# Transformer layer on 8 cores, down projection: which of seven Strassen products a pass ends with, and a limit on block loads under way

## The chip, the cores and the metric

The kernel is one program on the 8 cores of one Trainium2 chip (two dies, cores 0 to 3 and 4 to 7), each with its own eighth of the tokens. The metric is the time on the device in microseconds (us) of the slowest core. Engines are called by the profile's names: PE (TensorE), PEld (its weight loads), DVE (VectorE), ACT (ScalarE), POOL (GpSimd) and SP (SyncE, which here only issues DMAs; its rows, and those of other engines' queues, have a q). Unless another core is named, rows are of core 5, the slowest of the profiled execution.

## The reference, cut to what matters

```python
x = x + attention(layernorm(x))
h = layernorm(x)
gate = silu(qlinear(h, wq_gate, s_gate))
up = qlinear(h, wq_up, s_up)
x = x + qlinear(gate * up, wq_down, s_down)   # the down projection

def qlinear(x, wq, scale):
    W = (wq.astype(float32) - 128.0) * scale[:, None]
    return einsum('bsd,hd->bsh', x, W)
```

x is 4 x 2048 x 2048 in float32, the hidden size is 5632, the weights are integers from 0 to 255 held as int32. Each core makes 1024 rows of the output, 2048 columns wide.

## The kernel before, in words

Attention and the gate and up products come first and are not touched. The down projection, the last stage, computes for each core a 1024 x 2048 result from 1024 x 5632 gated values (`guA`, `guB`, in SBUF) and the weights `w_d`. It runs in two halves `s` = 0, 1 of 1024 output columns. In a half the result is four quarters of 512 rows x 512 columns each, held as four tiles `r` = 0..3 of 128 rows: `c11` (residual index `i` = 0), `c12` (1), `c21` (2) and `c22` (3). A half is computed with Winograd's form of Strassen's algorithm: seven products `k` = 0..6, called passes here, instead of eight.

A pass is 88 matmuls of 128x512: 22 chunks of the shared dimension, in six groups `j` (`DGRP`: five groups of four chunks, one of two), each for four PSUM banks, one for each row tile `r`. The stationary operand is either taken from `guA`/`guB` or is a sum that DVE makes into one of five `ga` tiles (`stationary`, L1505, operation A in the order below). The moving operand is a tile of `w_d` (`wd`, `e_wd` in the profile): a block ("11", "12", "22" or "21") loaded by POOL with a DMA that turns int32 into bf16 (L666), centred by ACT (minus 128, L1192), and for most passes combined with another block by DVE, in place (`moved`, L1601, operation B). There are 15 `wd` places for groups of four chunks and three for groups of two; the order in which places become free is `RELEASED`, and the table `BEFORE` names for each later load the tile whose place it takes. The last products of a pass, with the group `j` = 5, are ordered by bank, so that the four banks end one after another.

At the end of each bank DVE takes it over (`drain`, operation D) or ACT does (`keep_p2`, `keep_p3`, `keep_p1`). In each half passes 0 to 4 give the sums from which the quarters are put together; pass 5 then is the product P7, added to `c11` alone (L1628), and pass 6 is P4, which belongs to two quarters: DVE scales it from PSUM into `c22`'s tile (L1631), whose own output has left by then, and adds it to `c21` (L1634) and to `c11` (L1636). In between each quarter is multiplied with `s_down` (`scale`, L1650, operation C) and the residual, read back from DRAM into one of four `rsl` tiles, is added (`add_residual`, L1659, operation R). DVE does all this in the order that `down_order` writes out by hand for A, B, D, C and R.

SP issues the residual loads (L559), four tiles ahead, and the outputs, strictly in its own order: `c22` and `c12` as their residual is added (L583, L586), `c21` and `c11` after the last drain of a half (`finished`, L565 and L568). It waits for all output DMAs at the end. A place of PSUM is free for the next pass but one when the drain of the pass that used it is done (`bank_free` in `tensor`); bank `r` of pass 0 of the second half waits for pass 5 of the first.

```python
PMOVE = ("11", "11", "12", "11", "22", "21", "11")   # moving block of pass k
PSTAT = {...}                                        # passes whose stationary operand is a sum
        for r in range(4):      # the end of down_order's loop over s
            D(s, 5, r)
            C(s, 0, r)
            if s:
                R(s, 0, r)
        if s == 0:
            for r in range(4):
                A(1, 0, r)
                R(0, 0, r)
```

Of the kernel before, what the change touches and what calls it, by code (L numbers as in the profile page):

```python
# [33 lines left out]
RELEASED = ("12", "22", "21", "11")  # L34
# [146 lines left out]
def q_bank(n):  # L181
# [16 lines left out]
         4: ((0, 0), (1, 0), "add"), 5: ((1, 0), (1, 1), "sub")}  # L198
PMOVE = ("11", "11", "12", "11", "22", "21", "11")
# [4 lines left out]
def down_order(A, B, D, C, R):  # L204
# [3 lines left out]
    for s in range(2):  # L208
# [39 lines left out]
        B(s, 5, 0)  # L248
        R(s, 2, 3)
        for j in range(1, 4):  # L250
            A(s, 4, j)
            B(s, 5, j)
# [3 lines left out]
        B(s, 5, 4)  # L256
        A(s, 4, 5)
        B(s, 5, 5)
        A(s, 5, 0)
        for r in range(4):  # L260
            C(s, 3, r)
            R(s, 3, r)
            A(s, 5, r + 1)
        for r in range(4):
            D(s, 4, r)
        A(s, 5, 5)
        for r in range(4):
            B(s, 6, r)
            C(s, 1, r)
            if s:  # L270
                R(s, 1, r)
        B(s, 6, 4)
        B(s, 6, 5)
        for r in range(4):
            D(s, 5, r)
            C(s, 0, r)
            if s:
                R(s, 0, r)
        if s == 0:
            for r in range(4):  # L280
                A(1, 0, r)
                R(0, 0, r)
# [51 lines left out]
def build():  # L334
# [97 lines left out]
    def bankb(b):  # L432
# [39 lines left out]
    p6_done, p3_done, p1_done, p5_done, p7_done = sems(  # L472
        nc, "p6_done", "p3_done", "p1_done", "p5_done", "p7_done")
    scaled, res_done, p4_scaled, o21_done, o11_done = sems(
        nc, "scaled", "res_done", "p4_scaled", "o21_done", "o11_done")
# [18 lines left out]
    def sync(y):  # L494
# [66 lines left out]
        def finished(s):  # L561

            for r in range(4):
                y.wait_ge(o21_done, 4 * s + r + 1)
                y.dma_start(dout[place(s, 2, r)[0], place(s, 2, r)[1]],  # L565
                            c21[r].ap()).then_inc(o21_out[r], 16)
                y.wait_ge(o11_done, 4 * s + r + 1)
                y.dma_start(dout[place(s, 0, r)[0], place(s, 0, r)[1]],  # L568
                            c11[r].ap()).then_inc(o11_out[r], 16)

# [17 lines left out]
        finished(1)  # L588
# [6 lines left out]
    def gpsimd(q):  # L595
# [46 lines left out]
        for s, b, j in LOADS:  # L642
            g = (s, b, j)
            if g in BEFORE:
# [4 lines left out]
                elif b0 == "22":  # L649
                    product_end(7 * s0 + 4, j0)  # L650
                    q.wait_ge(sum_done, SUMS["B", s0, 5, j0])
                elif b0 == "21":
                    product_end(7 * s0 + 5, j0)
                    q.wait_ge(sum_done, SUMS["B", s0, 6, j0])
# [8 lines left out]
            elif b == "22" and j == 4:  # L663
                q.wait_ge(gu_done, 2 * HCN)
# [1102 lines left out]
```

## Time and profile before

| | us |
|---|---|
| median of 3 runs (lowest, highest) | 1346.55 (1346.25, 1348.36) |
| the profiled execution, its own time | 1348.53 |
| its span, slowest core (5) | 1347.0 |
| spans of the 8 cores | 1340.4 to 1347.0 |
| PE busy, share of the span | 1307.3 (97%) |
| DVE busy | 989.4 (73%) |
| ACT busy | 691.9 (51%) |
| down projection's matmuls on core 5, first start to last end | 1070.5 to 1336.6 |

The profiled execution took 1.98 us more than the median of the runs, and 1.5 us of its own time lie outside its span. Its spans and instructions are read against 1347.0 and 1348.53; a difference found there is then taken from the median.

### The profile page before, as it was taken

Reading aid. Unit: us, or ns where it says so; the run is one execution under the profiler, and the core shown is the slowest. Engines: PE = TensorE matmul, PEld = TensorE weight load, DVE = VectorE, ACT = ScalarE, POOL = GpSimd, SP = SyncE. Lnnn points to the kernel's source line nnn. Section 1 sums busy time; section 2 is a strip of 40 time slices with the busy share of each in tenths; the row PEclk is TensorE's granted clock in tenths of the full one; section 3 lists DMA queues with packets and bytes.
Section 4 is the critical chain, followed back from the end, with each engine's and each line's share of the span. In section 5 each row is a group of like instructions: output and inputs, shape, how many; then the busy total and the mean of one; then the engine's idle time right before and its main releaser. Section 6 shows DMA issues by size and latency. Waiting matters only on the chain.

```text
span 1347.0 us, 22834 instructions; the slowest of 8 cores (1340.4 to 1347.0 us)
## 1 busy us (share of the span) xinstructions
PE 1307.3 (97%) x7360; PEld 648.5 (48%) x7360; DVE 989.4 (73%) x1649; ACT 691.9 (51%) x766; POOL 126.7 (9%) x212
## 2 busy tenths in 40 slices
PE   2999999999999999999999999999999999999996
PEld 2455466666664444444444444444444444444443
DVE  5478667777774456878778787787877859877886
ACT  5576177777774343555545545455544654243400
POOL 1000011211111000000000000000000200110000
PEclk9999999999999999999999999999999999999998
DMA  8972134333208632644455445544455896797625
GB/s 220 231 240 50 18 61 75 70 64 64 48 2 169 207 125 94 126 83 80 90 94 94 79 81 93 95 89 79 84 95 94 137 168 118 115 193 185 118 82 106
DMA packets 41587, 145.31 MB, mean 108 GB/s; under 512 B 5120, under 2 KB 5248, under 8 KB 37504
## 3 DMA queue, kind: packets, MB, share of 16 engines
q0 software_dynamic: 25344, 90.19, 38.5%
q1 hardware_dynamic: 16128, 53.66, 13.5%
q8 instruction: 63, 1.03, 0.3%
q14 instruction: 52, 0.43, 0.1%
HBM read 217.23 MB, written 16.78 MB: 174 GB/s over the span
## 4 chain that ended last, share of the span: by engine, by line
PE 95%; DMA 2%; DVE 1%; ACT 1%; issue 1%; SPq 0%; DVEq 0%; ACTq 0%; POOLq 0%
PE ps L916 39%; PE ps L1013 19%; PE ps L753 8%; PE ps L868 8%; PE ps L814 5%; PE ps L786 4%; PE ps L715 4%; PE ps L702 4%; DMA a_xst<-x_kv 1%; PE ps L678 1%; DMA a_wv<-w_v 1%; PE ps L768 1%; PE ps L883 1%; PE ps L825 0%; ACT a_PT L1116 0%
## 5 line engine op out<-in xcount | busy, mean ns | idle before, releaser
L916 PE MATMUL ps<-c_x2T,d_ws 128*128 128x512 bf16 x1376 | 311.2, 379 | 0.0
L916 PE MATMUL ps<-d_xs,d_ws 128*128 128x512 bf16 x1024 | 235.0, 379 | 0.0
L1127 ACT ACTIVATE d_ws<-d_ws,s_zpv 128x2048 bf16<-128x2048 bf16 x86 | 167.2, 1992 | 112.1 <-DMA d_ws<-w_gu 112.0
L916 PEld LDWEIGHTS ps<-c_x2T,d_ws 128*128 128x128 bf16 x1376 | 134.5, 98 | 161.9
L1116 ACT ACTIVATE a_PT<-ps,s_nbq 128x1024 bf16<-128x1024 f32 (+1 forms) x192 | 169.1, 902 | 45.9 <-PE ps L786 26.3
L1013 PE MATMUL ps<-e_wd,e_ga 128*128 128x512 bf16 x880 | 190.6, 379 | 0.0
L916 PEld LDWEIGHTS ps<-d_xs,d_ws 128*128 128x128 bf16 x1024 | 100.1, 98 | 120.7
L1439 DVE TENSOR_TENSOR d_ws<-d_ws 128x1024 bf16<-128x1024 bf16 x215 | 134.8, 684 | 19.1 <-ACT d_ws L1127 19.1
L1013 PEld LDWEIGHTS ps<-e_wd,e_ga 128*128 128x128 bf16 x880 | 86.2, 98 | 103.8
L753 PE MATMUL ps<-a_xlT,a_wq 128*128 128x512 bf16 x512 | 134.8, 379 | 0.6 <-DVE s_qmx L1327 0.5
L1192 ACT ACTIVATE e_wd<-e_wd,s_zpv 128x2048 bf16<-128x2048 bf16 (+1 forms) x48 | 87.2, 1861 | 65.7 <-DMA e_wd<-w_d 65.7
L1154 ACT ACTIVATE d_gsil<-d_cs,s_sgt 128x512 f32<-128x512 f32 x88 | 60.9, 715 | 103.8 <-DVE d_cs L1552 79.9
L868 PE MATMUL ps<-a_wo,a_oT 128*128 128x512 bf16 x512 | 112.0, 379 | 0.0
L633 POOL DMA_DIRECT2D d_ws<-w_gu x86 | 45.4, 533 | 583.9 <-PE ps L916 405.9
L814 PE MATMUL ps<-a_VT,a_PT 128*128 128x129 bf16 x1152 | 96.8, 220 | 1.0 <-DVE a_PT L1364 0.9
L786 PE MATMUL ps<-a_qT,a_KT 128*128 128x512 bf16 (+3 forms) x384 | 93.7, 326 | 2.0 <-ACT a_PT L1116 1.8
L814 PEld LDWEIGHTS ps<-a_VT,a_PT 128*128 128x128 bf16 x1152 | 77.7, 98 | 32.9 <-issue 13.4
L1601 DVE TENSOR_TENSOR e_wd<-e_wd,e_wd 128x2048 bf16<-128x2048 bf16 (+1 forms) x60 | 67.2, 1128 | 18.8 <-ACT e_wd L1192 18.8
L868 PEld LDWEIGHTS ps<-a_wo,a_oT 128*128 128x128 bf16 x512 | 49.7, 98 | 58.5 <-issue 0.2
L1166 ACT COPY d_cs<-ps 128x512 f32<-128x512 f32 x88 | 48.7, 577 | 33.5 <-PE ps L916 24.9
L1555 DVE TENSOR_TENSOR d_cs<-d_cs,ps 128x512 f32<-128x512 f32 x44 | 30.2, 687 | 46.2 <-PE ps L916 46.0
L1505 DVE TENSOR_TENSOR e_ga<-e_guA 128x2048 bf16<-128x2048 bf16 x40 | 48.6, 1221 | 17.7 <-PE ps L1013 17.7
(112 smaller groups left out, 1497.4 us busy)
## 6 DMA issues: line engine op xcount, KB each, us to landing
d_ws<-w_gu POOLq DMA_DIRECT2D x86, 512.0 KB, 8.2
e_wd<-w_d POOLq DMA_DIRECT2D x40, 512.0 KB, 13.4
a_xst<-x_kv SPq DMA_DIRECT2D x15, 1024.0 KB, 10.3
a_wq<-w_q POOLq DMA_DIRECT2D x16, 512.0 KB, 6.6
a_wo<-w_o POOLq DMA_DIRECT2D x16, 512.0 KB, 8.5
c_xo<-x_kv SPq DMA_DIRECT2D x8, 1024.0 KB, 7.6
r_buf<-c_rt SPq DMA_DIRECT2D x8, 1024.0 KB, 5.0
e_rsl<-r_buf SPq DMA_DIRECT2D x32, 256.0 KB, 9.2
```

The costliest lines, as they stand in the source:

```text
L753: mm = e.matmul(bank(q_bank(n)), wq[h % 3].ap()[:, mc * 128:(mc + 1) * 128], xlT[c].ap()[:, mc * 512:(mc + 1) * 512], start=(mc == 0), sto ...
L786: mm = e.matmul(bank(2 * (U % 2) + j)[:, c0:512], KT.ap()[:, g * T + j * 1024 + kp * 128: g * T + j * 1024 + (kp + 1) * 128], qT[h % 2].ap ...
L814: mm = e.matmul(bank(b)[:, place * VW:(place + 1) * VW], PT[U % 4].ap()[:, j * 512 + i * 128:j * 512 + (i + 1) * 128], VT.ap()[:, v0:v0 + VW],
L868: mm = e.matmul(bank(n % 6), oT.ap()[:, h * 1024 + k * 128:h * 1024 + (k + 1) * 128], wo[h].ap()[:, p * 512:(p + 1) * 512], start=(h == 0) ...
L916: mm = e.matmul(bank(m_bank(q, k)), weights(q, w0 + c * 128, 128), moving[k](c), start=(c == 0), stop=(c == 7))
L1013: return e.matmul(bank(DBANK[(7 * s + k) % 2][r]), left, right, start=(j == 0 and p == 0), stop=(j == NB - 1 and p == DGRP[j] - 1))
L1116: s.activation(PT[U % 4].ap().rearrange("p (j q) -> p j q", j=2)[:, :, c0:512], bank(2 * (U % 2), 2).rearrange("p (j q) -> p j q", j=2)[:, ...
L1127: s.activation(half, half, AF.Identity, bias=zpv.ap()).then_inc(wz_done, 1)
L1154: s.activation(gsil[i].ap(), cs[i].ap(), AF.Silu, scale=sgt.ap()[:, 2 * p + row:2 * p + row + 1]).then_inc(silu_done, 1)
L1192: s.activation(wd[i].ap(), wd[i].ap(), AF.Identity, bias=zpv.ap()).then_inc(cz_done, 1)
L1439: v.tensor_tensor(weights(q, dst), weights(q, one), weights(q, two), op).then_inc(ws_done, 1)
L1601: v.tensor_tensor(piece(dst), piece(one), piece(two), op).then_inc(sum_done, 1)
```

## The change

Passes 5 and 6 change places. Pass 5 is now P4, which goes into `c21` and `c11`, and pass 6 is P7, which goes into `c11` alone. The moving operand of P7 (B(s, 6, j)) is still made first, since it frees block "22"; that of P4 (B(s, 5, j)) is made from it a pass earlier than before. The sums of the stationary operand of P7 (A(s, 6, j)) are made during pass 5, the last of them, with `j` = 5, when the first group of pass 6 has ended. `c11` gets its scale and its residual before both products and then takes two scaled additions. SP sends `c21` a pass earlier, before the residual additions of `c12` in the second half. Places are freed in the order "12", "22", "11", "21". Besides, POOL waits, before each load that takes over a place, until the load before the previous one has landed.

```diff
-RELEASED = ("12", "22", "21", "11")
+RELEASED = ("12", "22", "11", "21")
...
-         4: ((0, 0), (1, 0), "add"), 5: ((1, 0), (1, 1), "sub")}
-PMOVE = ("11", "11", "12", "11", "22", "21", "11")
+         4: ((0, 0), (1, 0), "add"), 6: ((1, 0), (1, 1), "sub")}
+PMOVE = ("11", "11", "12", "11", "22", "11", "21")
...
         A(s, 4, 5)
-        B(s, 5, 5)
-        A(s, 5, 0)
+        B(s, 6, 5)
         for r in range(4):
+            B(s, 5, r)
             C(s, 3, r)
             R(s, 3, r)
-            A(s, 5, r + 1)
+        B(s, 5, 4)
+        B(s, 5, 5)
+        A(s, 6, 0)
         for r in range(4):
             D(s, 4, r)
-        A(s, 5, 5)
+            C(s, 0, r)
+            A(s, 6, r + 1)
         for r in range(4):
-            B(s, 6, r)
             C(s, 1, r)
-            if s:
+            R(s, 0, r)
+        for r in range(3):
+            D(s, 5, r)
+        A(s, 6, 5)
+        D(s, 5, 3)
+        if s:
+            for r in range(4):
                 R(s, 1, r)
-        B(s, 6, 4)
-        B(s, 6, 5)
-        for r in range(4):
-            D(s, 5, r)
-            C(s, 0, r)
-            if s:
-                R(s, 0, r)
         if s == 0:
             for r in range(4):
                 A(1, 0, r)
-                R(0, 0, r)
...
             if m == 12:
-                finished(0)
-                y.wait_ge(p4_scaled, 4)
+                for p in range(4):
+                    y.wait_ge(o21_done, p + 1)
+                    y.dma_start(dout[place(0, 2, p)[0], place(0, 2, p)[1]],
+                                c21[p].ap()).then_inc(o21_out[p], 16)
+                for p in range(4):
+                    y.wait_ge(o11_done, p + 1)
+                    y.dma_start(dout[place(0, 0, p)[0], place(0, 0, p)[1]],
+                                c11[p].ap()).then_inc(o11_out[p], 16)
+                y.wait_ge(p7_scaled, 4)
                 scales(1)
+            elif (s, i, r) == (1, 1, 0):
+                for p in range(4):
+                    y.wait_ge(o21_done, 4 + p + 1)
+                    y.dma_start(dout[place(1, 2, p)[0], place(1, 2, p)[1]],
+                                c21[p].ap()).then_inc(o21_out[p], 16)
...
-        finished(1)
+        for r in range(4):
+            y.wait_ge(o11_done, 4 + r + 1)
+            y.dma_start(dout[place(1, 0, r)[0], place(1, 0, r)[1]],
+                        c11[r].ap()).then_inc(o11_out[r], 16)
...
+            if g in BEFORE:
+                g0 = LOADS[LOADS.index(g) - 2]
+                q.wait_ge(wd_in[PLACES[g0]], 16 * FILLS[g0])
             n = DGRP[j] * 512
             q.dma_start(wd[PLACES[g]].ap(),
...
             if k == 0 and s:
-                e.wait_ge(p7_done, 4 * (s - 1) + r + 1)
+                e.wait_ge(p4_scaled, 4 * (s - 1) + r + 1)
...
             elif k == 1 and s:
-                e.wait_ge(p4_scaled, 4 * (s - 1) + r + 1)
+                e.wait_ge(p7_scaled, 4 * (s - 1) + r + 1)
...
             elif k == 5:
-                v.wait_ge(p5_done, 8 * s + 2 * r + 2)
-                v.tensor_tensor(c11[r].ap(), b, c11[r].ap(), ALU.add).then_inc(p7_done, 1)
-            else:
                 v.wait_ge(o22_out[r], 16 * (s + 1))
                 v.tensor_tensor(c22[r].ap(), b, sdb.ap()[:, 0:512], ALU.mult).then_inc(p4_scaled, 1)
                 v.wait_ge(p4_scaled, m)
                 v.wait_ge(res_done, ADDS[(s, 2, r)])
                 v.tensor_tensor(c21[r].ap(), c21[r].ap(), c22[r].ap(), ALU.add).then_inc(o21_done, 1)
                 v.wait_ge(res_done, ADDS[(s, 0, r)])
+                v.tensor_tensor(c11[r].ap(), c11[r].ap(), c22[r].ap(), ALU.add).then_inc(p4_done, 1)
+            else:
+                v.wait_ge(p4_done, m)
+                v.wait_ge(o21_done, m)
+                v.tensor_tensor(c22[r].ap(), b, sdb.ap()[:, 0:512], ALU.mult).then_inc(p7_scaled, 1)
+                v.wait_ge(p7_scaled, m)
                 v.tensor_tensor(c11[r].ap(), c11[r].ap(), c22[r].ap(), ALU.add).then_inc(o11_done, 1)
```

The order of the built program shows this at two places. In its names `e_c210` to `e_c213` are the four tiles of `c21`, `e_c110` to `e_c113` those of `c11`, `e_c120` on those of `c12`, `e_c220` on those of `c22`; the number behind the underscore is a buffer's.

First SP at the end of the kernel, before:

```order
L586 DMA out<-e_c123_172 128x512
L565 DMA out<-e_c210_161 128x512
L568 DMA out<-e_c110_173 128x512
L565 DMA out<-e_c211_162 128x512
L568 DMA out<-e_c111_174 128x512
L565 DMA out<-e_c212_163 128x512
L568 DMA out<-e_c112_175 128x512
L565 DMA out<-e_c213_164 128x512
L568 DMA out<-e_c113_176 128x512
```

and with the change:

```order
L559 DMA e_rsl3_159<-r_buf 128x512
L579 DMA out<-e_c210_161 128x512
L579 DMA out<-e_c211_162 128x512
L579 DMA out<-e_c212_163 128x512
L579 DMA out<-e_c213_164 128x512
L588 DMA out<-e_c120_169 128x512
L588 DMA out<-e_c121_170 128x512
L588 DMA out<-e_c122_171 128x512
L588 DMA out<-e_c123_172 128x512
L592 DMA out<-e_c110_173 128x512
L592 DMA out<-e_c111_174 128x512
L592 DMA out<-e_c112_175 128x512
L592 DMA out<-e_c113_176 128x512
```

The four outputs of `c21` have moved ahead of those of `c12`, so only the four of `c11` are left for the end, where there were eight.

Then DVE between the halves, with the first half's last residual addition to `c11`, the drains, and the stationary sums of the second half's pass 0. Before:

```order
L1505 TENSOR_TENSOR e_ga0_151<-e_guA_131 128x2048
L1659 TENSOR_TENSOR e_c110_173<-e_c110_173,e_rsl0_156 128x512
L1505 TENSOR_TENSOR e_ga1_152<-e_guA_131 128x2048
L1659 TENSOR_TENSOR e_c111_174<-e_c111_174,e_rsl1_157 128x512
L1505 TENSOR_TENSOR e_ga2_153<-e_guA_131 128x2048
L1659 TENSOR_TENSOR e_c112_175<-e_c112_175,e_rsl2_158 128x512
L1505 TENSOR_TENSOR e_ga3_154<-e_guA_131 128x2048
L1659 TENSOR_TENSOR e_c113_176<-e_c113_176,e_rsl3_159 128x512
L1505 TENSOR_TENSOR e_ga4_155<-e_guB_132 128x2048
L1631 TENSOR_TENSOR e_c220_165<-ps,e_sdb_160 128x512
```

and with the change:

```order
L1669 TENSOR_TENSOR e_c113_176<-e_c113_176,e_rsl3_159 128x512
L1635 TENSOR_TENSOR e_c220_165<-ps,e_sdb_160 128x512
L1638 TENSOR_TENSOR e_c210_161<-e_c210_161,e_c220_165 128x512
L1640 TENSOR_TENSOR e_c110_173<-e_c110_173,e_c220_165 128x512
...
L1512 TENSOR_TENSOR e_ga4_155<-e_guB_132 128x1024
L1635 TENSOR_TENSOR e_c223_168<-ps,e_sdb_160 128x512
L1638 TENSOR_TENSOR e_c213_164<-e_c213_164,e_c223_168 128x512
L1640 TENSOR_TENSOR e_c113_176<-e_c113_176,e_c223_168 128x512
L1512 TENSOR_TENSOR e_ga0_151<-e_guA_131 128x2048
```

The residual additions and twelve instructions of drains (three for each row tile) now stand ahead of the sum into `e_ga0`, the first operand of the second half; before, that sum stood ahead of the residual additions, and the three-instruction drains came after it.

## Rows read from the trace of the kernel before

**Rows 1.** Spans and mean granted clock of cores 0, 2 and 5

```profile
core 0: 1343.0 us, clock 0.999
...
core 2: 1346.7 us, clock 0.998
...
core 5: 1347.0 us, clock 0.997
```

**Rows 2.** Busy time by stretch: us, PE, PEld, DVE, ACT, POOL, clock, DMA share, GB/s

```profile
1130.00:1336.58 206.58, 206.58 (x958) 93.44 (x955) 168.65 (x209) 61.04 (x46) 12.67 (x24) 1.00 0.65 132
```

**Rows 3.** Timeline of the last 3 us of work: start, us, engine, line, operation

```profile
1335.12 1.46 PE L1013 MATMUL ps<-e_wd,e_guB 128*128 128x512 bf16 x6
...
1336.76 0.69 DVE L1631 TENSOR_TENSOR e_c<-ps,e_sdb 128x512 f32<-128x512 f32 x1
...
1337.62 0.69 DVE L1634 TENSOR_TENSOR e_c<-e_c,e_c 128x512 f32<-128x512 f32 x1 [0.17 <-DVE e_c L1631]
1338.23 0.69 DVE L1636 TENSOR_TENSOR e_c<-e_c,e_c 128x512 f32<-128x512 f32 x1
1338.39 0.33 SPq L565 DMA_DIRECT2D out<-e_c  x1
1339.01 0.33 SPq L568 DMA_DIRECT2D out<-e_c  x1
```

**Rows 4.** Busy time by stretch, from the last drain to the end

```profile
1336.70:1347.00 10.30, 0.00 (x0) 0.00 (x0) 2.04 (x4) 0.00 (x0) 0.00 (x0) 0.63 0.91 150
```

**Rows 5.** Timeline of core 2, its last two DMA issues

```profile
1339.87 0.33 SPq L565 DMA_DIRECT2D out<-e_c  x1
1340.49 0.33 SPq L568 DMA_DIRECT2D out<-e_c  x1
```

**Rows 6.** DMA issues of core 2 from 1340.3: count, size, us to landing

```profile
out<-e_c SPq DMA_DIRECT2D x1, 256.0 KB, 5.9
```

**Rows 7.** DMA issues, cores 2 and 5, around 1286 to 1303: outputs of c22, second half

```profile
out<-e_c SPq DMA_DIRECT2D x4, 256.0 KB, 3.9
...
out<-e_c SPq DMA_DIRECT2D x4, 256.0 KB, 3.6
```

**Rows 8.** Outputs of L565 on core 0, from issue to landing

```profile
DMA to landing us min/median/max: 2.7/10.3/19.2
```

**Rows 9.** DMA issues from 1308 to 1317.3: outputs of c12, second half

```profile
out<-e_c SPq DMA_DIRECT2D x4, 256.0 KB, 5.7
```

**Rows 10.** Timeline of PE around pass 6 of the first half

```profile
1184.47 13.98 PE L1013 MATMUL ps<-e_wd,e_guA 128*128 128x512 bf16 x64
1198.28 5.34 PE L1013 MATMUL ps<-e_wd,e_guB 128*128 128x512 bf16 x24
1203.46 6.85 PE L1013 MATMUL ps<-e_wd,e_ga 128*128 128x512 bf16 x31
```

**Rows 11.** SP's issue of the residual tile that R(0, 0, 3) adds, and its landing

```profile
1167.07 0.32 SPq L559 DMA_DIRECT2D e_rsl<-r_buf  x1
...
e_rsl<-r_buf SPq DMA_DIRECT2D x1, 256.0 KB, 24.6
```

**Rows 12.** Timeline of DVE between the halves: sums and drains

```profile
1189.11 1.22 DVE L1505 TENSOR_TENSOR e_ga<-e_guA 128x2048 bf16<-128x2048 bf16 x1
...
1207.19 0.69 DVE L1505 TENSOR_TENSOR e_ga<-e_guB 128x1024 bf16<-128x1024 bf16 x1 [2.52 <-PE ps L1013]
1207.80 0.68 DVE L1631 TENSOR_TENSOR e_c<-ps,e_sdb 128x512 f32<-128x512 f32 x1
...
1209.87 0.68 DVE L1631 TENSOR_TENSOR e_c<-ps,e_sdb 128x512 f32<-128x512 f32 x1
```

**Rows 13.** DMA queues from 1161 to 1221: packets, MB, share of 16 engines

```profile
q0 software_dynamic: 2070, 6.98, 71.6%
q1 hardware_dynamic: 2138, 3.91, 29.8%
```

**Rows 14.** Timeline of ACT in the second half, ahead of block "22"

```profile
1235.20 0.59 ACT L1200 COPY e_c<-ps 128x512 f32<-128x512 f32 x1 [2.71 <-DMA out<-e_c]
1235.68 6.83 ACT L1192 ACTIVATE e_wd<-e_wd,s_zpv 128x2048 bf16<-128x2048 bf16 x4
```

More of the change, by code:

```diff
@@ L247, in down_order @@
         A(s, 4, 0)
-        B(s, 5, 0)
+        B(s, 6, 0)
         R(s, 2, 3)
@@ L251, in down_order @@
             A(s, 4, j)
-            B(s, 5, j)
+            B(s, 6, j)
         for r in range(4):
@@ L471, in build @@
     p2_kept, p3_kept, p1_kept = sems(nc, "p2_kept", "p3_kept", "p1_kept")
[L472 to L475, printed above, removed]
+    p6_done, p3_done, p1_done, p5_done, p4_done = sems(
+        nc, "p6_done", "p3_done", "p1_done", "p5_done", "p4_done")
+    scaled, res_done, p4_scaled, p7_scaled, o21_done, o11_done = sems(
+        nc, "scaled", "res_done", "p4_scaled", "p7_scaled", "o21_done", "o11_done")
     def gu(hc, lo, hi):
@@ L559, in residual @@
             y.dma_start(rsl[m % 4].ap(), drbuf[rows, cols]).then_inc(rs_in[m % 4], 16)
[L561 to L569, printed above, removed]
         scales(0)
@@ L1009, in down @@
             else:
-                c = 512 * (k == 6) + 128 * r
-                left = gu(2 * (4 * j + p) + (k == 6), c, c + 128)
+                c = 512 * (k == 5) + 128 * r
+                left = gu(2 * (4 * j + p) + (k == 5), c, c + 128)
             right = wd[PLACES[(s, PMOVE[k], j)]].ap()[:, p * 512:(p + 1) * 512]
@@ L1587, in moved @@
             elif k == 5:
+                v.wait_ge(sum_done, SUMS["B", s, 6, j])
+            else:
                 v.wait_ge(cz_done, LOADS.index((s, "21", j)) + 1)
-            else:
-                v.wait_ge(sum_done, SUMS["B", s, 5, j])
-            if k in (1, 3, 6):
-                n = 7 * s + {1: 0, 3: 1, 6: 3}[k]
+            if k in (1, 3, 5):
+                n = 7 * s + {1: 0, 3: 1, 5: 3}[k]
                 if j < 5:
@@ L1626, in drain @@
             elif k == 5:
-                v.wait_ge(p5_done, 8 * s + 2 * r + 2)
-                v.tensor_tensor(c11[r].ap(), b, c11[r].ap(), ALU.add).then_inc(p7_done, 1)
-            else:
                 v.wait_ge(o22_out[r], 16 * (s + 1))
@@ L1635, in drain @@
                 v.wait_ge(res_done, ADDS[(s, 0, r)])
+                v.tensor_tensor(c11[r].ap(), c11[r].ap(), c22[r].ap(), ALU.add).then_inc(p4_done, 1)
+            else:
+                v.wait_ge(p4_done, m)
+                v.wait_ge(o21_done, m)
+                v.tensor_tensor(c22[r].ap(), b, sdb.ap()[:, 0:512], ALU.mult).then_inc(p7_scaled, 1)
+                v.wait_ge(p7_scaled, m)
                 v.tensor_tensor(c11[r].ap(), c11[r].ap(), c22[r].ap(), ALU.add).then_inc(o11_done, 1)
@@ L1641, in scale @@
             if i == 0:
-                v.wait_ge(p7_done, 4 * s + r + 1)
+                v.wait_ge(p5_done, 8 * s + 2 * r + 2)
             elif i == 1:
```

11 lines of the change are left out of this document (5 added, 6 removed).

## Prediction

> **What bounds the kernel now.** I read the spans of the cores first: the slowest is core 5 with 1347.0 us, core 2 is 0.3 us behind it and core 0 is 4.0 us behind, all at nearly the full clock [rows 1]. So the end of more than one core has to be looked at. Next, the busy time by stretch: from 1130 to the last matmul at 1336.58 PE is busy 206.58 of 206.58 us, at full clock, while DVE has 168.65 and the DMA engines 0.65 of it [rows 2]. In this stretch lie all the passes that the change touches, and no instruction in it makes PE wait. What other engines or DMAs gain there is worth nothing; only what makes PE wait costs, and only what comes after the last matmul can be gained.
>
> That end is what the timeline shows [rows 3]. The last group of matmuls starts at 1335.12 and ends at 1336.58 (1.46 us). DVE scales the last bank from 1336.76, adds it to `c21` from 1337.62 and to `c11` from 1338.23; SP sends the last tile of `c21` at 1338.39 and that of `c11` at 1339.01. From there to the end of the span it is 8.0 us in which no engine works. The DMA engines do: from 1336.7 to the end they are busy 0.91 of the time and move 150 GB/s [rows 4]. What they move is eight outputs of 256 KB, two for each row tile; a row tile ends every ten matmuls, and a matmul takes 0.216 us (88 of them from 1184.47 to 1203.46 [rows 10]), so 512 KB every 2.16 us. On core 2 the last two are issued at 1339.87 and 1340.49 [rows 5], and the last lands 5.9 us later [rows 6], at 1346.4; the span ends 0.3 us after that. On core 0, which ends 4 us earlier, the quickest output took 2.7 us [rows 8]. How long outputs queue sets a good part of where a core ends.
>
> **The end, part by part.** (1) One addition less after the last bank. What was the `c21` addition's place is now the `c11` addition's; it ends 0.6 us sooner, and the last issue moves to where the last of L565 stands: from 1340.49 to 1339.87 on core 2 [rows 5], from 1339.01 to 1338.39 on core 5 [rows 3]. That is 0.6 us, on the path.
>
> (2) Four outputs instead of eight. The price is the time from the last issue to its landing, L, now 5.9 us on core 2. No row has four outputs of 256 KB 2.16 us apart and nothing else, so I bound it. From below: 2.7 us, the quickest output on core 0 [rows 8]. From above: 7.7 us, which is what the end of core 5 amounts to if nothing gets quicker (8.0 less 0.3), and 5.9 on core 2. In between, two stretches of the second half have the same size of tile with one output and one residual load together: about 3.5 us apart they land in 3.6 us on core 5 and 3.9 on core 2 [rows 7], about 2.5 us apart in 5.7 us [rows 9]. That is 512 KB in 3.5 us (some 150 KB a us) against 512 KB in 2.5 us (200). The end now asks for 512 KB in 2.16 us (237), and with the change for 256 KB in 2.16 us (119), less than the lighter of the two. I take 3.5 us, just under the row it is nearest to. From 5.9 that is 2.4 us on core 2.
>
> (3) The sum, for each core's end: last issue, plus L, plus 0.3. Core 2: 1339.87 + 3.5 + 0.3 = 1343.7. Core 5: 1338.39 + 3.5 + 0.3 = 1342.2. Core 2 becomes the slowest, and the span goes from 1347.0 to 1343.7, 3.3 us less. The profiled execution took 1348.53, so it would take 1345.2; the median of the runs is 1.98 us below it, and 1346.55 less 3.3 is **1343.2 us**.
>
> The Trainium skill, in DMA: Bandwidth & Descriptors, section "Anatomy of one DMA", puts a DMA at about 2.0 us plus its bytes over 436 GB/s, which for 256 KB gives an estimate of 2.6 us. Core 0's shortest, 2.7, agrees with it [rows 8], the 5.9 and 7.7 do not; with 2.6 in place of my 3.5 the sum would be 4.2 us.
>
> **What costs nothing, and its cover.** Two additions per row tile are now made with P4 and one with P7, each preceded by one scaling, where it was one unscaled addition for P7 and a scaling with two additions for P4: one DVE instruction more for each row tile and half, 8 in all, at 0.6 us from start to start some 5 us. DVE is idle 38 us of the 206.58 [rows 2], and PE's operands are made many us ahead, except at the place below. The sums A(s, 6, j) take the place of A(s, 5, j) in number and size, as do the moved B. In the last pass DVE has, after pass 6's first group (3.5 us in), one short sum, three instructions of drain and four residual additions, some 5.5 us, and the first drain of pass 6 comes 58 matmuls or 12.5 us into the pass: covered.
>
> SP sends `c21` of the second half ahead of `c12`; behind that wait only outputs of `c12` queue, whose residual additions come after the same drain on DVE, so it costs them nothing. By these counts the eight outputs are issued from about 1318 to 1329, before the first output of `c11` at about 1332; if they back up, L grows (the first rival). In the first half `c21` leaves a pass sooner. ACT waited for those outputs before it could copy the second half's pass 0 (2.71 us for one copy), and then ran four centrings without a gap from 1235.68, so that block had long landed [rows 14]. That wait should go. It is worth nothing: PE did not wait for ACT.
>
> The limit on block loads adds a wait on POOL, behind which only later block loads queue. From 1161 to 1221 the two DMA queues moved 2070 and 2138 packets, nearly the same number, while loads and outputs lay many deep in both [rows 13]. Their shares are thus set packet by packet, not by how much is queued, and two loads under way keep the queue's share as long as one of them is unfinished: no effect on the others, none on the loads' rate, except for gaps between a landing and the next start. Those would help the outputs and delay the blocks, which have the slack that [rows 14] shows.
>
> The Trainium skill, same page, section "Queues, rings and completion order", states that each DMA engine takes turns between its queues at packet granularity. By this rule the limit is worth nothing and the sum stays at 3.3 us; if instead depth gave a share, the outputs would land sooner with the limit. The equal packet counts agree with the rule.
>
> **Rivals.** *The end stays crowded.* The first outputs of `c11` meet the last of eight outputs of `c21` and `c12`, and all eight cores write at once. For it: an output takes 5.7 us to land at 200 KB a us [rows 9], and those eight are issued at about that rate. Against it: some 7 us pass between the last of them and the last issue but one. With L from 4.1 to 7.7 the gain is 2.7 down to 0.6 us (core 5: 1338.39 + 7.7 + 0.3 = 1346.4): 1343.9 to 1345.9. Chance 0.25.
>
> *The end is as quiet as on core 0.* L is 2.7 or a little more on all cores, gain 3.9 to 4.2 us: 1342.4 to 1342.7. For it: at half the load the queue may not form at all. Against: core 2 never reached it, even at one output in 3.5 us [rows 7]. The estimate from the page named above gives this too. Chance 0.2.
>
> *PE waits at the start of the second half.* This is the one that ends on the other side. Before, the sum into `e_ga0` was done at 1190.3, 13 us ahead of its first matmul at 1203.46 [rows 10, 12]. Now it stands behind R(0, 0, 3) and the drains of P4. R(0, 0, 3) needs a residual tile that was issued at 1167.07 and took 24.6 us [rows 11]: it landed at 1191.7, in the DMA traffic of the block loads. From there: residual addition 0.6, three drains of 2.07 each (1207.80 to 1209.87) 6.2, the short sum 0.6, the fourth drain 2.1, the first sum 1.2 [rows 12]: 10.7 us, done at 1202.4, with 1.0 us to spare on core 5. Each us that the tile lands later than 1192.7 is a us of PE's idle time and goes onto the end. A delay of 3.3 us eats the gain (1346.5), one of more than 6.0 makes the kernel slower by over 0.2%; at 7 it would be 1350.2. For it: a margin of 1.0 us after a load of 24.6. Against: its place in SP's order is the same, nothing is put ahead of it, and it is issued rather sooner, since R(0, 3, r) no longer stands between sums that waited for PE. Chance 0.09, of it 0.05 beyond the point.
>
> *The block loads starve.* With two loads under way each landing is followed by a gap of an issue and a start, and the blocks of the second half come later than PE wants them. Before, they had landed by 1235.68 and pass 2, which uses block "22", starts two passes of 19.0 us after 1203.46, at 1241.5, with the later groups after that [rows 10, 14]. Some 6 us of delay are free; then it costs PE one for one. Chance 0.04, half of it over the bound.
>
> That the change does not do what it says at the end is excluded by the orders of SP and DVE.
>
> **Numbers.** Forecast with L from 3.0 to 4.1: 0.42. I take 0.2% (2.7 us) as about what a measurement of this kernel can tell from no change. Faster by more than that: 0.42 + 0.2 = 0.62. Within: 0.25 + 0.04 + 0.02 = 0.31. Slower: 0.05 + 0.02 = 0.07. The range goes from the quiet end less the scatter of the runs (1342.4 less some 0.6) to a fully crowded end (1345.9) and a stall of up to 4 us in the place of it: 1341.8 to 1347.0. The three runs spread over 2.1 us, which the median of the next ones has to be seen against.
>
> **What would show it.** Right: PE still busy without a gap from 1130 to its last matmul; four outputs of `c11` at the end, the last issued about 1.8 us after the last matmul and landing in some 3.5 us; the cores' ends closer together, with the one whose matmuls end last the slowest; no wait of ACT for an output. Wrong: L still over 4.1 us (crowded end), or idle time of PE on L1020, where the matmul now stands, at the first group of the second half, released by DVE's sum (the stall), or in its pass 2 behind ACT (starved). The whole forecast falls if the last matmul ends later than it did by more than the executions scatter.

## The result, and the profile after

| | before | with the change |
|---|---|---|
| median of 16 runs each, one comparison (us) | 1346.46 | 1344.68 |
| ratio, 95% interval | | 0.9984 (0.9976 to 0.9992) |
| profiled execution, its own time (span) | 1348.53 (1347.0) | 1344.19 (1342.7) |
| time from the last matmul to the end, slowest core | 10.4 | 4.7 |

Faster by 0.16%, some 2.1 us (1.1 to 3.2 by the interval). The medians differ by 1.8 us; they include two slow executions of each sixteen, of 1465 us or more, which the ratio leaves out. The forecast was 3.3 us less, 1343.2. Its direction is right and the time is inside the stated range, but 3.3 us lies just beyond the interval, and the size is under the 2.7 us that the case with a chance of 0.62 asked for: what came is the case "within", which had 0.31.

The profiled executions' own times differ by more, 4.34 us. That gap is the main thing to explain. By the medians of the table it is made of 1.78 us between the two kernels, 2.07 by which the profiled execution of before was longer than its median, and 0.49 by which that of the change was shorter.

The spans by core of the changed kernel, which answer to [rows 1]:

```profile
core 1: 1342.1 us, clock 1.000
...
core 5: 1342.2 us, clock 0.999
core 6: 1342.7 us, clock 1.000
```

Core 6 is the slowest, and 0.5 us separate it from the next. Its busy time by stretch (us, PE, PEld, DVE, ACT, POOL, clock, DMA share, GB/s), up to the last matmul and behind the last drain, which answers to [rows 2, 4]:

```profile
1130.00:1337.98 207.98, 207.98 (x964) 94.09 (x962) 175.29 (x221) 62.69 (x46) 13.20 (x25) 1.00 0.67 136
1338.20:1342.70 4.50, 0.00 (x0) 0.00 (x0) 1.38 (x2) 0.00 (x0) 0.00 (x0) 0.85 0.31 118
```

PE is busy the whole time again. Core 6 had its last matmul 1.4 us later than core 5 before, but that is a difference between cores: over the eight of them the last matmuls end at 1334.2 to 1338.1 before and at 1334.2 to 1338.0 with the change, so nothing was gained or lost ahead of them. Nor is the gain one of the clock: it is 1.00 up to the last matmul in both, and the 0.63 and 0.85 behind it are of a stretch in which PE has nothing to do. The DMA engines, busy 0.91 of the old end, are busy 0.31 of the new one. Its last instructions, from the timeline, and the landing of the last output, from the DMA issues, which answer to [rows 3, 6]:

```profile
1338.23 0.69 DVE L1644 TENSOR_TENSOR e_c<-ps,e_sdb 128x512 f32<-128x512 f32 x1 [0.67 <-PE ps L1020]
1339.02 0.69 DVE L1646 TENSOR_TENSOR e_c<-e_c,e_c 128x512 f32<-128x512 f32 x1
1339.81 0.33 SPq L592 DMA_DIRECT2D out<-e_c  x1
```

```profile
out<-e_c SPq DMA_DIRECT2D x1, 256.0 KB, 2.6
```

One scaling, one addition, an issue 1.83 us after the last matmul (1339.81), a landing in 2.6 us. Before, these were 2.43 us and, on cores 2 and 5, 5.9 and 7.7 us. Over all eight cores the last landing took 3.2 to 8.2 us before and takes 2.5 to 3.8 with the change.

### The profile page after: what moved, and what is told of

It is laid out like the page before. It is cut to its first block, busy times and chain, and to the rows that moved or that the text cites. A ratio compares the mean times of both kernels' runs of the same rounds, so it can differ in the third digit from the quotient of the medians.

```text
span 1342.7 us, 22882 instructions; the slowest of 8 cores (1339.3 to 1342.7 us)
## 1 busy us (share of the span) xinstructions
PE 1308.6 (97%) x7360; PEld 648.8 (48%) x7360; DVE 994.2 (74%) x1657; ACT 692.2 (52%) x766; POOL 126.8 (9%) x212
## 4 chain that ended last, share of the span: by engine, by line
PE 92%; DMA 4%; DVE 1%; ACT 1%; issue 1%; SPq 0%; POOL 0%; DVEq 0%; ACTq 0%; POOLq 0%
PE ps L923 39%; PE ps L1020 16%; PE ps L760 8%; PE ps L875 8%; PE ps L821 5%; PE ps L793 4%; PE ps L722 4%; PE ps L709 4%; DMA e_wd<-w_d 2%; DMA a_xst<-x_kv 1%; PE ps L685 1%; DMA a_wv<-w_v 1%; PE ps L775 1%; PE ps L890 1%; PE ps L832 0%
## 5 line engine op out<-in xcount | busy, mean ns | idle before, releaser
L1020 PE MATMUL ps<-e_wd,e_ga 128*128 128x512 bf16 x880 | 190.8, 379 | 0.0
L1020 PEld LDWEIGHTS ps<-e_wd,e_ga 128*128 128x128 bf16 x880 | 86.1, 98 | 103.8
L1608 DVE TENSOR_TENSOR e_wd<-e_wd,e_wd 128x2048 bf16<-128x2048 bf16 (+1 forms) x60 | 67.1, 1129 | 21.8 <-ACT e_wd L1199 21.8
L1512 DVE TENSOR_TENSOR e_ga<-e_guA 128x2048 bf16<-128x2048 bf16 x40 | 48.6, 1220 | 18.2 <-PE ps L1020 18.2
```

The source lines that it names most:

```text
L1020: return e.matmul(bank(DBANK[(7 * s + k) % 2][r]), left, right, start=(j == 0 and p == 0), stop=(j == NB - 1 and p == DGRP[j] - 1))
L1608: v.tensor_tensor(piece(dst), piece(one), piece(two), op).then_inc(sum_done, 1)
```

## The experiments

Every ratio is to the kernel before in the same comparison. Stretches and cores are those of each kernel's own profile; lines of code are its own too, so L1013 of before is L1020 with the change and L1014 to L1024 in variants.

**The kernel before, once more.** No edit.

> The kernel before once more, for a second look at its end. Theory (the end is a queue of eight outputs whose length differs from execution to execution): the ratio to the kernel before is 1.000, and the time from the last matmul to the end on the slowest core is again well over the changed kernel's 4.7 us, somewhere from 6 to 10.5 us, but not the same on the same cores as in the first profile (8.7 on core 2, 10.4 on core 5). If it is 8.5 or more on the slowest core again, the medians should have moved by the 4.3 us of the spans, and the theory doesn't explain why they moved by 1.8. Rival (the slow landings of the first profile are fixed to cores 2, 4, 5 and 7): the same four cores show landings of 5.6 us and more at the end.

Ratio 1.001 (1.0001 to 1.0019), for the same program: 0.1% is what such a comparison can be off by, so the intervals are somewhat too narrow. The 0.9984 does not stand alone: the exchange alone comes to 0.9982 and the change once more to 0.9987 below. The slowest core is now 7; the last issue on its timeline, and the landings of the last outputs of cores 7 and 4:

```profile
1341.29 0.33 SPq L568 DMA_DIRECT2D out<-e_c  x1
```

```profile
out<-e_c SPq DMA_DIRECT2D x1, 256.0 KB, 5.1
...
out<-e_c SPq DMA_DIRECT2D x1, 256.0 KB, 3.5
```

From the last matmul (1338.86) to the end (1346.69) it is 7.8 us on core 7, and 6.0 to 6.3 us on the seven others. In the first profile it was 8.7 us and more on four cores. So the rival with fixed cores falls, and so does the idea that the queue is always as long as in the profile that the prediction was made from.

**The limit alone**, put into the kernel before.

```diff
+            if g in BEFORE:
+                g0 = LOADS[LOADS.index(g) - 2]
+                q.wait_ge(wd_in[PLACES[g0]], 16 * FILLS[g0])
```

> The kernel before with only the wait on POOL added: a block load that takes over a place waits until the load before the previous one has landed. Theory (packets share the DMA engines by turns, PE waits for nothing): ratio 1.000 within 0.001, no idle time of PE after 1130, and the residual tile that R(0, 0, 3) adds lands in about the time it took before (24.6 us on core 5). Rival (the depth of the queue of loads holds outputs and residual tiles up): that tile and the outputs of the first half land sooner by 5 us or more, and block 22 of the second half lands later than the 1233 us of before; the ratio still 1.000, since PE does not wait for them. A third: the limit starves the blocks, PE waits and the ratio is over 1.001.

Ratio 1.0007 (0.9995 to 1.0019): no change that can be told. But PE did wait on one core, 2. Its waits from 1130 on, and the timeline around them:

```profile
PE ps L1016 <- DVE e_wd L1604: 3.0, 2, 2.4
```

```profile
1237.64 0.58 ACT L1203 COPY e_c<-ps 128x512 f32<-128x512 f32 x1 [4.60 <-DMA out<-e_c]
...
1250.29 1.15 ACT L1195 ACTIVATE e_wd<-e_wd,s_zpv 128x1024 bf16<-128x1024 bf16 x1 [2.39 <-DMA e_wd<-w_d]
...
1256.42 3.61 PE L1016 MATMUL ps<-e_wd,e_guB 128*128 128x512 bf16 x16 [2.39 <-DVE e_wd L1604]
```

The last tile of block "22" landed at 1250.2 on this core (1220 to 1233 in the two profiles of the kernel before), ACT centred it at 1250.3, DVE's combinations were late for PE at 1256.4. The tile that R(0, 0, 3) adds took 10.5 to 15.5 us over the eight cores, 12.2 on the mean, against 12.1 to 22.1, mean 16.4, in the second profile of the kernel before. So the rival on the depth of the queue is right in both directions (4 us rather than its 5), and the theory that the limit leaves the landings as they are is not. The third, a ratio over 1.001, is not shown, though its mechanism is there on one core.

**The exchange alone**: the changed kernel without those three lines of the limit.

> The changed kernel without the wait on POOL, so with the exchange of the passes alone. Theory (the gain lies wholly in the outputs at the end): ratio 0.9984 as for the whole change, between 0.9976 and 0.9992, and 4.6 to 4.8 us from the last matmul to the end. Rival (the limit is what keeps the second half's start free): the residual tile of R(0, 0, 3) lands 5 us later than with the limit, at about 1191, and the first stationary sum of the second half, ready 9.8 us ahead of its matmul with the limit, is ready less than 3 us ahead or late; if late, the ratio goes to 0.999 and above.

Ratio 0.9982 (0.9973 to 0.9991), the whole change's within noise. The DMA issues of core 1, the slowest (its last output), and of core 2 (the tile of R(0, 0, 3)), and DVE on core 2 between the halves:

```profile
out<-e_c SPq DMA_DIRECT2D x1, 256.0 KB, 2.4
...
e_rsl<-r_buf SPq DMA_DIRECT2D x1, 256.0 KB, 25.8
```

```profile
1192.14 0.69 DVE L1666 TENSOR_TENSOR e_c<-e_c,e_rsl 128x512 f32<-128x512 f32 x1 [6.28 <-DMA e_rsl<-r_buf]
...
1201.62 3.49 DVE L1509 TENSOR_TENSOR e_ga<-e_guA 128x2048 bf16<-128x2048 bf16 x3
```

The end is as short as with the limit. PE is busy without a gap from 1130 on, on every core. Before that, at 1122 to 1129, it waits for DVE on two cores, most on core 1, the slowest:

```profile
PE ps L1017 <- DVE e_wd L1605: 2.5, 2, 1.8
```

This place is pass 2 of the first half, ahead of all that the change touches. Every kernel here has such waits there on some of its cores, with the limit and without: up to 1.6 and 1.9 us in the two profiles of the kernel before, 0.5 on core 6 in that of the change. Such waits move a core's end by up to as much as the change gains.

Between the halves DVE waited 6.28 us for the tile, and the first sum of the second half, the first of the three in the last of the rows of DVE, is ready at 1202.8, 3.4 us before its matmul at 1206.2; on the other cores whose matmul records are complete the margin is 4.5 to 8.8 us. Over all cores the tile took 20.3 to 25.8 us; with the limit it took 10.8 to 18.8, and the margin is 9.8 to 9.9 us on the six cores with complete records. So the limit does guard this place, though in this run it needed no guard.

**Eight outputs at the end again.** The changed kernel, with `c21` of the second half held back.

```diff
-            elif (s, i, r) == (1, 1, 0):
-                for p in range(4):
-                    y.wait_ge(o21_done, 4 + p + 1)
-                    y.dma_start(dout[place(1, 2, p)[0], place(1, 2, p)[1]],
-                                c21[p].ap()).then_inc(o21_out[p], 16)
...
         for r in range(4):
+            y.wait_ge(p7_scaled, 4 + r + 1)
+            y.dma_start(dout[place(1, 2, r)[0], place(1, 2, r)[1]],
+                        c21[r].ap()).then_inc(o21_out[r], 16)
             y.wait_ge(o11_done, 4 + r + 1)
```

> The changed kernel, but SP holds the second half's four outputs of c21 back and sends each between the scaling and the addition of the last pass, so eight outputs leave in the end again, the last still that of c11, issued as in the changed kernel. Theory (the number of outputs in the queue sets the landing): the last output takes over 4 us to land on the slowest core instead of 2.5, and of the change's 0.16% at most a third is left, ratio 0.9995 (0.9988 to 1.0003). Rival (the gain is the addition that no longer stands ahead of the last issue, or lies elsewhere): ratio stays at 0.9984 and the landing takes 2.5 to 3 us.

Ratio 1.0001 (0.9991 to 1.0011): the gain is gone, with all of the new order on PE, DVE and POOL in place. It was expected that up to a third might be left. Against the exchange alone, in the same comparison, it is 0.0019 more, nearly twice what the same program was off by. The last landings of cores 2 and 3:

```profile
out<-e_c SPq DMA_DIRECT2D x1, 256.0 KB, 5.5
...
out<-e_c SPq DMA_DIRECT2D x1, 256.0 KB, 6.9
```

Other cores have 3.2 to 4.6 us. On core 2, the slowest, the last issue comes 1.83 us after the last matmul, as with the change, and from that matmul to the end it is 7.65 us. PE also waited once there, 0.45 us in pass 2 of the second half.

**Four outputs at the end of the kernel before.**

```diff
-                y.dma_start(dout[place(s, 2, r)[0], place(s, 2, r)[1]],
-                            c21[r].ap()).then_inc(o21_out[r], 16)
+                if s == 0:
+                    y.dma_start(dout[place(s, 2, r)[0], place(s, 2, r)[1]],
+                                c21[r].ap()).then_inc(o21_out[r], 16)
...
-            y.wait_ge(o21_out[r], 32)
+            y.wait_ge(o21_out[r], 16)
```

The second part takes the wait for the outputs that are no longer sent out of SP's last waits.

> The kernel before, with all its computation and all its waits of SP, but the four tiles of c21 of the second half are not sent out (that part of the output is left out), so four outputs leave at the end instead of eight, the last 0.6 us later than in the changed kernel. Theory (the number of outputs is the gain): the last lands in 2.5 to 2.7 us, from the last matmul to the end it is 5.2 to 5.4 us on every core, and the ratio is 0.9986 (0.9977 to 0.9995), near to the whole change's. Rival (the gain comes from the exchange of the passes in another way, such as the addition or the earlier outputs of the first half): ratio over 0.9995.

Ratio 0.9988 (0.9979 to 0.9997): by the point values three quarters of the change's gain come from sending four outputs fewer, with nothing exchanged; the interval holds the whole gain and nearly none of it. The spans of all executions say the same more plainly: with four outputs the slowest core ends 1.5 us sooner on the mean, and the average core too. Six cores have 5.2 to 5.3 us from the last matmul to the end; on cores 6 and 7 each of the four took 4.0 or 4.1 us, and there it is 6.8 us. The outputs of `c12` just ahead of them had taken up to 8.0 us on these two cores. The expectation for every core was missed on those two. Cores 6 and 5, last landings:

```profile
out<-e_c SPq DMA_DIRECT2D x1, 256.0 KB, 4.0
...
out<-e_c SPq DMA_DIRECT2D x1, 256.0 KB, 2.5
```

**One load under way** (the index in the limit is 1 instead of 2), and **three** (3).

> The changed kernel with one block load under way instead of two. Theory (with the limit, a load's own time from issue to landing sets the rate of loads, and outputs and residual tiles get what the queue of loads leaves free): the residual tile of R(0, 0, 3) lands in under 12 us on all cores (10.8 to 18.8 with two), the last tile of block 22 of the second half lands after 1255 (1234 to 1245 with two), and PE waits for it in pass 2 of the second half: 5 us or more, ratio 1.003 to 1.02. Rival (packets take turns, the limit changes nothing): the residual tile lands as with two, PE does not wait, ratio 0.9984.

> The changed kernel with three block loads under way. Theory (fewer loads under way: outputs and residual tiles sooner, blocks later): residual tile of R(0, 0, 3) between the limit of two (10.8 to 18.8 us) and none (20.3 to 25.8), the last tile of block 22 between 1234 to 1245 and 1224 to 1233, no idle time of PE in either half, ratio 0.9983 as with two and with none, since PE waits in none of them. Rival: with two some executions wait for block 22, so with three the ratio is lower by 0.0005 or more.

With one: ratio 1.0171 (1.0156 to 1.0187), within the expected range at its upper end. The tile of R(0, 0, 3) landed in 5.0 to 8.7 us, the last tile of block "22" at 1267 to 1277. PE's waits on core 6, the slowest, from 1130 on:

```profile
PE ps L1020 <- DVE e_wd L1608: 10.2, 3, 6.7
PE ps L1020 <- ACT e_c L1207: 8.0, 1, 8.0
PE ps L1020 <- DVE e_ga L1512: 1.9, 1, 1.9
```

The 8.0 us are a copy of ACT that stands behind late loads in its order. The three sum to 20.1 us, but this core's span is 29.5 us longer than that of the slowest core with the change. Part of the rest is slower matmuls behind the waits, at a lower granted clock:

```profile
1243.47 7.03 PE L1020 MATMUL ps<-e_wd,e_ga 128*128 128x512 bf16 x24 [3.22 <-DVE e_wd L1608]
```

```profile
1240.00:1250.00 10.00, 6.78 (x25) 2.71 (x24) 2.52 (x3) 3.07 (x2) 1.06 (x2) 0.83 0.55 96
1250.00:1260.00 10.00, 1.98 (x7) 0.58 (x5) 2.45 (x2) 5.94 (x6) 1.05 (x2) 0.75 0.55 91
```

24 matmuls took 7.03 us there, where at 0.216 us each they take 5.2. The clocks of 0.83 and 0.75 are means over time at the upper level, 2.4 GHz, and at the lower, 1.2 GHz.

With three: ratio 0.9988 (0.9979 to 0.9997), tile of R(0, 0, 3) in 20.9 to 25.0 us, block "22" at 1222 to 1233, no wait of PE. Three is like none in both, where a value between was expected. Three is a limit all the same: without one, 5 or 6 loads are under way at most from 1161 to 1195, by their issues and landings. That the time differs from that with two or none is not shown, since the intervals overlap.

**The change once more, and half tiles.** The last row tile of `c11` is scaled, added and sent in two halves of 256 columns; another variant leaves the limit out as well.

```diff
-        for r in range(4):
+        for r in range(3):
...
+        for n in range(2):
+            y.wait_ge(o11_done, 8 + n)
+            y.dma_start(dout[place(1, 0, 3)[0], 1024 + 256 * n:1280 + 256 * n],
+                        c11[3].ap()[:, 256 * n:256 * n + 256]).then_inc(o11_out[3], 16)
...
-                v.tensor_tensor(c22[r].ap(), b, sdb.ap()[:, 0:512], ALU.mult).then_inc(p7_scaled, 1)
-                v.wait_ge(p7_scaled, m)
-                v.tensor_tensor(c11[r].ap(), c11[r].ap(), c22[r].ap(), ALU.add).then_inc(o11_done, 1)
+                parts = ((0, 256), (256, 512)) if m == 8 else ((0, 512),)
+                for lo, hi in parts:
+                    v.tensor_tensor(c22[r].ap()[:, lo:hi], b[:, lo:hi], sdb.ap()[:, lo:hi],
+                                    ALU.mult).then_inc(p7_scaled, 1)
+                for n, (lo, hi) in enumerate(parts):
+                    v.wait_ge(p7_scaled, m + n)
+                    v.tensor_tensor(c11[r].ap()[:, lo:hi], c11[r].ap()[:, lo:hi],
+                                    c22[r].ap()[:, lo:hi], ALU.add).then_inc(o11_done, 1)
```

> The changed kernel, but the very last row tile of c11 is scaled, added and sent in two halves of 256 columns. Theory (after the change the end is one scaling, one addition and one landing, in this order, 1.83 us and 2.5 us on the slowest core): the second half's issue comes 1.4 to 1.7 us after the last matmul, its 128 KB land in 2.1 to 2.5 us, the end comes 0.2 to 0.7 us sooner after the last matmul (4.0 to 4.5 instead of 4.6 to 4.7), and the ratio, about 0.9981, can't be told from 0.9984. Rival: the fixed cost of a second DMA behind the first makes the last landing 2.6 us or more and nothing is gained.

> The changed kernel once more, on the chip on which the version with half tiles is timed again. Theory: ratio 0.9984 to the kernel before, between 0.9975 and 0.9992; 4.5 to 4.8 us from the last matmul to the end on the slowest core; no idle time of PE after 1130. Rival (the two-load limit now and then starves block 22): a wait of PE in pass 2 of the second half of 0.4 to 3 us on one core or more, as in the run with the limit alone.

> The version with half tiles again (last row tile of c11 scaled, added and sent in two halves), beside the changed kernel on one chip. Theory (it shortens the end from 4.7 to 4.2 us and nothing else): the ratio lies 0.0003 to 0.0005 below that of the changed kernel in the same comparison. Rival (the 0.9973 of its first comparison was real): 0.0008 or more below it.

> Half tiles, without the wait on POOL. Theory (the limit is worth nothing on the time): the same ratio as with half tiles and the limit, within 0.0005, 4.2 us from the last matmul to the end. Rival (the limit costs time by late blocks): lower by 0.0007 or more. The other way (the limit protects the start of the second half): higher by 0.0007 or more, with PE waiting there.

In its first comparison the version with half tiles came to 0.9973 (0.9962 to 0.9984); the last landing took 2.0 or 2.1 us on six cores, but 2.6 and 2.9 on cores 7 and 4. In one comparison with all three: the change 0.9987 (0.9979 to 0.9996), half tiles 0.9980 (0.9971 to 0.9989), half tiles without the limit 0.9977 (0.9968 to 0.9986); medians 1345.08, 1343.94 and 1344.22 against 1347.24. The end of half tiles on its slowest core of this second profile, 3, from the timeline, and the landing of its last two outputs:

```profile
1337.93 0.75 DVE L1650 TENSOR_TENSOR e_c<-ps,e_sdb 128x256 f32<-128x256 f32 x2 [0.67 <-PE ps L1024]
1338.60 0.75 DVE L1654 TENSOR_TENSOR e_c<-e_c,e_c 128x256 f32<-128x256 f32 x2
1339.11 0.81 SPq L596 DMA_DIRECT2D out<-e_c  x2
```

```profile
out<-e_c SPq DMA_DIRECT2D x2, 128.0 KB, 2.0
```

From the last matmul to the end it is 4.2 to 4.3 us on seven of the cores, 5.3 on the eighth. The last issue comes no sooner (1.86 us after the last matmul against the 1.4 to 1.7 expected, since four short instructions take as long as two); the 0.4 us is the shorter landing alone. That it beats the changed kernel by these 0.4 us is shown by the profile, not by the time: 0.0007 between two ratios is inside their intervals. It is the best version here by its end.

The change once more lies within its expected ratio, and its end takes 4.6 us on the slowest core. But no idle time of PE after 1130 was expected, and that was missed: in this second profile of the change PE waited on core 1, the slowest, as the rival has it. Its waits from 1130 on, and the second of the two on its timeline:

```profile
PE ps L1020 <- DVE e_wd L1608: 1.3, 2, 0.7
```

```profile
1262.69 0.59 PE L1020 MATMUL ps<-e_wd,e_guB 128*128 128x512 bf16 x2 [0.65 <-DVE e_wd L1608]
```

The last tile of block "22" had landed at 1249.4 there. Another 1.3 us it waited in pass 2 of the first half, as kernels without the limit do. From 1130 on, PE waits in three of the six profiles with two loads under way, on one core each (0.45, 1.3 and 3.0 us), and in none of the six with three loads or without a limit. So in the changed kernel the limit costs up to some 1.3 us in some executions.

## Why the prediction was right and where it was wrong

**What bounds the kernel, and where a gain can be: right.** From 1130 on PE is busy throughout in the changed kernel's first profile and in that of the exchange alone, and the order of the passes is worth what it does to the end.

**Term (1), 0.6 us for one addition less: right in the profile.** The last issue comes 1.83 us after the last matmul instead of 2.43. Whether it shows in the time was not told apart: with eight outputs and this term, the ratio is 1.0001.

**Term (2), the landing L, mis-sized at both ends.** After the change L is 2.6 us, not 3.5: the quiet end, the rival with a chance of 0.2, came about, because outputs at 119 KB a us per core do not queue at all on most cores. By this alone the gain would be 4.2 us, near the 4.3 of the two spans. The Trainium skill (DMA: Bandwidth & Descriptors, "Anatomy of one DMA") gives 2.0 us plus bytes over 436 GB/s, fitted to DMAs that GpSimd issues; for 256 KB that is 2.6 us as an estimate, and the measured 2.6 agrees, for outputs that SP issues. It was the better price for this row than my reading between busier rows. For 128 KB the same section of the Trainium skill gives 2.3 us as an estimate, and the half tiles took 2.0 to 2.1. Before the change, L on the slowest core in a usual execution was less than the 5.9 us that I took, as the next step shows.

**The step that failed is the one from the profiled execution to the median.** I took L before, 5.9 us on core 2 with 7.7 on core 5, as the kernel's, and took the whole difference from a median of runs. The profiled execution had taken 1.98 us more than that median, and I treated this as an offset that has nothing to do with the end. The second profile of the same kernel has 5.1 us on its slowest core and 3.3 to 3.5 on most others. With those, the end shrinks from 7.8 to 4.7 us (3.1 us) if the core that ends last is crowded, and from 6.0 or 6.3 to 4.7 (1.3 to 1.6) if it is not. The measured 2.1 us lies between. Put into the prediction's own sum, 2.1 = 0.6 + L - 2.6, it gives an L before of about 4.1 us, as an estimate.

The executions that were timed without a trace bear this out. Of the 14 executions of the kernel before on which the ratio of the change rests, one alone was longer than the profiled one's 1348.53. In the comparison of the exchange alone, the span of the slowest core of the kernel before is 1344.1 to 1346.7 in 28 of 32 executions and 1348.3 to 1348.7 in the other four. On the mean it falls from 1345.7 to 1343.2, and the mean over all eight cores falls from 1343.0 to 1341.1. So most of the gain is on every core, not only on crowded ones. That the longer executions of the kernel before are those with a long queue at the end is argued from this, not shown.

That the forecast came as near as 1.2 us is in part luck. It took 1.8 us too much for L before, 0.9 too much for L after, and 0.3 too much by subtracting core 2's new end from core 5's old one; the second of these works against the other two.

Why some cores are crowded and others not, in one execution and with the same program, stays open; the cores change from one execution to the next. One thing the traces do show: in each of five profiles with crowded ends the two cores with the longest landings among their last eight outputs are neighbours, 4 and 5, then 6 and 7, in the two of the kernel before, 2 and 3 with the limit alone and with eight outputs held back, 6 and 7 with four outputs in the old order.

**The crowd comes with the number of outputs: shown** from both sides, by eight outputs in the new order (1.0001) and four in the old (0.9988). Four do not exclude it: two cores still had landings of 4.0 us with four in the old order, and one of 3.8 with the change.

**The limit: the direction "worth nothing" in time was right, its reason wrong.** I held that two loads under way keep their queue's share, and put the gaps between loads at nothing. The DMA queues from 1161 to 1221, on core 6 of the changed kernel and core 2 without the limit, answer to [rows 13]:

```profile
q0 software_dynamic: 1710, 5.71, 59.7%
q1 hardware_dynamic: 2812, 5.14, 32.9%
```

```profile
q0 software_dynamic: 2070, 7.01, 74.8%
q1 hardware_dynamic: 2197, 4.02, 27.1%
```

These two are single cores. On the mean of all eight the two queues moved 2188 and 2177 packets before the change, 2134 and 2415 without a limit, and 1735 and 2782 with it: the loads' queue moves some 400 fewer and the other some 370 more. The Trainium skill (DMA: Bandwidth & Descriptors, "Queues, rings and completion order") states that each DMA engine takes turns between its queues by the packet. The unequal counts with two loads agree with it only if the engines at times found nothing in the loads' queue. That is argued, not shown: from 1161 to 1195 there is never a moment without a load under way, and 1.9 are on the mean. What is shown is that two loads do not keep the share, and three do (2112 and 2568). Landings of 10.8 to 18.8 us instead of 20.3 to 25.8 for the tile of R(0, 0, 3), and 1234 to 1245 instead of 1224 to 1233 for block "22", are the two sides of it.

**PE at the start of the second half: margin of 1.0 us predicted on core 5, none used up.** With the change it is 9.8 us there; without the limit 3.4 us at the least. The chain of steps was right (10.7 us predicted from the tile's landing to the first sum's end; 1192.0 to 1202.8 on core 2 without the limit is 10.8), only the tile came sooner. With the limit DVE no longer waits for it.

**Starved blocks: a small part of it came true.** I gave it 0.04 and 6 us of room. The room was larger: last tiles of block "22" that landed up to 1245.4 made nobody wait in the change's first profile, where the latest before was 1233. In one of two profiles of the change PE waited 1.3 us in pass 2 of the second half, on the slowest core, and 3.0 us on one core with the limit alone; with one load under way the kernel takes 1.7% longer. The wait of ACT for outputs did go, on every core; without the limit 1.2 to 3.1 us of it are left on four cores.

## What to carry to other kernels

Count the outputs that are issued while the last results are drained, and weigh their landing, not only the engines: a result part that is final a pass earlier should leave then. Before subtracting something read in one profile from a median, look at a second execution, above all where the amount is a queue that several cores make together. A limit on transfers under way moves time between queues; it wants its own check of who is late next.

## What the runs showed of the hardware that was not expected

- An output of 256 KB lands in 2.4 to 2.6 us on most cores when four follow each other 2.16 us apart (the most was 3.8 with the change, 4.1 with four in the old order), and one of 128 KB in 2.0 to 2.1 us on most: half the size saves 0.4 to 0.5 us.
- Eight such outputs from each core in the same time land in 3.2 to 3.5 us on some cores and up to 8.2 us on others of the same chip and execution, and it is not the same cores each time, but mostly two neighbours.
- The number of block loads under way sets how long the residual tile beside them takes, and with a step between three and two: 20.3 to 25.8 us without a limit, 20.9 to 25.0 with three, 10.8 to 18.8 with two, 5.0 to 8.7 with one, all in the new order. In the old order it was 12.1 to 24.6 us without a limit and 10.5 to 15.5 with two.
- Behind waits of PE of 3 to 8 us, with one load under way, the granted clock was 0.83 and 0.75 in two stretches of 10 us, and 24 matmuls took 7.03 us instead of 5.2.
